# A six-stage Perceiver kernel on Trainium2: first inputs in slices, experts in halves, distances through Ln and Exp

**Trace summary.** The page is one execution under the profiler, slowest core; times in us unless marked ns, Lnnn a source line. Parts: engine busy times, 40 slices in busy tenths (PEclk is TensorE's granted clock), DMA queues, the critical chain, the costliest instruction groups (busy, mean ns, idle before and its releaser), DMA issues.

```text
span 281.1 us, 4096 instructions; the slowest of 8 cores (275.8 to 281.1 us)
## 1 busy us (share of the span) xinstructions
PE 265.9 (95%) x1659; PEld 201.4 (72%) x1659; DVE 129.4 (46%) x244; ACT 112.2 (40%) x236; POOL 28.2 (10%) x37
## 2 busy tenths in 40 slices
PE   5799999999999997979999979999999999999996
PEld 4688898888887886868576566546578895867642
DVE  0659165372466766765036821605133553256411
ACT  1638347373536775656236048512022510113010
POOL 1051000000000000000030000198001000110000
PEclk9999999999999999999999968999999999999999
DMA  6987000000004006936999800600049999986000
GB/s 183 291 201 223 10 0 5 0 0 0 2 0 149 2 0 210 260 129 190 282 155 275 312 25 1 250 14 0 0 62 274 209 264 285 242 316 262 0 2 9
DMA packets 22529, 35.81 MB, mean 127 GB/s; under 512 B 3632, under 2 KB 8768, under 8 KB 22512
## 3 DMA queue, kind: packets, MB, share of 16 engines
q1 hardware_dynamic: 22512, 35.57, 45.1%
HBM read 35.50 MB, written 0.07 MB: 126 GB/s over the span
## 4 chain that ended last, share of the span: by engine, by line
PE 79%; DMA 11%; DVE 6%; ACT 2%; issue 1%; SPq 0%; DVEq 0%; ACTq 0%
PE PS L1129 68%; DMA cw_q<-in_L_xattn_Wq 8%; PE PS L1154 8%; DVE negmax L828 3%; PE PS L1647 3%; DMA wkv_raw<-in_L_xattn_Wk 3%; ACT probs L591 1%; DVE probs_t L838 1%; DVE ot_x L854 0%; SPq L403 0%; ACT c_p L720 0%; DVE c_pt_lo L796 0%; DVE c_max L1027 0%; DVE wkv_lo L796 0%; DVE x_own L1124 0%
## 5 line engine op out<-in xcount | busy, mean ns | idle before, releaser
L796 DVE TENSOR_TENSOR kst<-PS,kst 64x512 fp32r<-64x512 f32 x32 | 22.0, 689 | 27.6 <-ACT kst L549 27.0
L1129 PEld LDWEIGHTS PS<-ident 128*128 128x128 f32 x146 | 20.3, 212 | 7.7 <-issue 5.8
L549 ACT ACTIVATE kst<-PS 64x512 fp32r<-64x512 f32 x32 | 19.0, 594 | 16.7 <-PE PS L1129 16.2
L479 POOL TENSOR_TENSOR rstd<-var_eps,nhalf 128x1 f32<-128x1 f32 (+1 forms) x6 | 3.3, 552 | 208.6 <-DVE var_eps L786 208.6
L1129 PE MATMUL PS<-ident 128*128 128x128 f32 x146 | 22.7, 304 | 1.6 <-POOL ident L482 1.6
L591 ACT ACTIVATE probs<-PS,negmax 128x512 f32<-128x512 f32 x32 | 21.6, 686 | 4.5 <-DVE negmax L831 4.5
L1129 PE MATMUL PS<-ct_hi,wkv_hi 128*128 128x512 f32 x48 | 19.5, 405 | 1.5 <-DVE wkv_lo L796 1.5
L828 DVE TENSOR_REDUCE negmax<-PS 128x1 f32<-128x1024 f32 x16 | 19.4, 1220 | 2.1 <-PE PS L1129 2.0
L1129 PE MATMUL PS<-ct_hi,wkv_lo 128*128 128x512 f32 x48 | 19.2, 399 | 0.0
L1129 PE MATMUL PS<-ct_lo,wkv_hi 128*128 128x512 f32 x48 | 19.2, 399 | 0.0
L1129 PE MATMUL PS<-wkv_hi,ct_hi 128*128 128x512 f32 x48 | 19.1, 397 | 0.0
(11 more groups left out here) (309 smaller groups left out, 488.3 us busy)
## 6 DMA issues: line engine op xcount, KB each, us to landing
e_val<-in_L_ffn_values SPq DMA_DIRECT2D x4, 1024.0 KB, 12.8
ctx_in<-in_ctx SPq DMA_DIRECT2D x4, 768.0 KB, 6.5
cx<-in_ctx SPq DMA_DIRECT2D x1, 3072.0 KB, 21.3
wq_x<-in_L_xattn_Wq SPq DMA_DIRECT2D x1, 1024.0 KB, 14.6
wo_x<-in_L_xattn_Wo SPq DMA_DIRECT2D x1, 1024.0 KB, 5.1
gwv<-in_L_attn_Wv SPq DMA_DIRECT2D x1, 1024.0 KB, 5.7
gwg<-in_L_attn_Wg SPq DMA_DIRECT2D x1, 1024.0 KB, 13.1
gwo<-in_L_attn_Wo SPq DMA_DIRECT2D x1, 1024.0 KB, 15.0
```

Of the source, the lines that this page charges most:

```text
L479: pool.tensor_tensor(rstd[0:rows, :], var_eps[0:rows, :], nhalf[0:rows, :], ALU.pow).then_inc(norm_rstd, 1)
L549: return act.activation(out_ap, in_ap, ACT.Copy, scale=scale)
L796: return dve.tensor_tensor(out_ap, full, high.bitcast(F32), ALU.subtract)
L1129: return pe.matmul(bank_ap, lhsT, rhs, start=first, stop=last)
```

**Starting point.**

- times of two runs: 299.8 and 281.97 us, median 290.88
- profiled execution: 283.24 us; span of its slowest core (2) 281.1 us
- spans of the 8 cores: 277.1, 278.6, 281.1, 276.6, 277.4, 278.7, 278.7, 275.8 us
- TensorE busy on core 2: 265.9 us of 281.1 (95%)
- VectorE, ScalarE, GpSimd busy: 129.4, 112.2 and 28.2 us
- chain that ended last: 79% TensorE, 11% DMA, 6% VectorE, 2% ScalarE

**Task.**

```python
x = x + cross_attention(_layernorm(x), ctx_768, Wq, Wk, Wv, Wo, bo)   # 8 heads of 64, 2048 keys
x = x + gated_linear_attention(_layernorm(x), ...)                    # 16 heads, a scan over rows
x = x + attention_of_the_top_64_rows(_layernorm(x), ...)
x = x + cross_attention_with_one_head(_layernorm(x), ctx_768, ...)
x = x + self_attention(_layernorm(x), w_qkv, b_qkv, w_out, b_out)     # 16 heads of 32, by distance:
    #   scores = dot * dot / (|q|^2 + |k|^2 - 2 dot + 1e-6), minus 1e9 for later rows, softmax, times v
x = x + experts(_layernorm(x), expert_sel, keys, values)              # 16 experts, hidden size 128:
    #   out = sum over e of sigmoid(x . sel_e) * relu(x @ keys_e) @ values_e
```

**Change tried.** Three edits, made together.

**Start.** The first context chunk is loaded as three slices of 128 columns (512 bytes a piece), each with its own semaphore `ctx_first`; Wk's three slices are issued by ScalarE, ahead of its own work, each with its own semaphore `wk_in`; Wv, chunk 1 and then x follow on SP. TensorE gets 14 fillers, turns slice 0, gets 3 more, and turns slice 1 and 2 between the products of the slices before. The first norm moves on VectorE behind the keys of chunk 0 and the low part of chunk 1, and `turn_norm(0, 7)` behind the values of chunk 0.

**Self-attention.** The reciprocal becomes exp(-ln(d)) on ScalarE, in place in `a_inv`, with the table set that has both functions (loaded where `exp_and_others` was). VectorE makes the scores of both pairs; GpSimd's two operations go. The 10 fillers become 2.

**Experts.** The `e_key` product is made in two halves of two experts a group (256 wide, banks 5 and 2), relu and gate, transposes and copies likewise; the `e_val` product in halves of the output columns (banks 7 and 4), and the last additions and the store in halves of columns. The ten fillers there go.

```diff
-            for g in range(NCH):
+            for d in range(KC):
+                src = a["ctx_768"][0, 0:CH, tile_cols(d)].rearrange("(t p) d -> p t d", p=P)
+                sp.dma_start(ctx_in[0][:, :, tile_cols(d)], src).then_inc(ctx_first[d], 16)
+            wide(wkv_raw[:, 1, :, :], a["L0_xattn_Wv"], wv_in)
+            for g in range(1, NCH):
...
-            sp.wait_ge(x_done, 6)
-            sp.dma_start(out, x_own[:, :]).then_inc(out_done, 16)
+            for i, half in enumerate(HALVES):
+                sp.wait_ge(x_done, 6 + i)
+                sp.dma_start(out[:, half], x_own[:, half]).then_inc(out_done, 16)
...
             for d in range(KC):
+                act.dma_start(wkv_raw[:, 0, d, :], a["L0_xattn_Wk"][d * P:(d + 1) * P, :]).then_inc(wk_in[d], 16)
...
+            act.wait_ge(a_ps, ADEN_PS)
+            for pair in PAIRS_OF_TILES:
+                link(act.activation(a_inv[:, pair, :], by_tile(2, KD)[:, pair, :], ACT.Ln))
+                act.activation(a_inv[:, pair, :], a_inv[:, pair, :], ACT.Exp, scale=-1.0).then_inc(ainv_done, 1)
...
-            dve.wait_ge(x_in, 16)
-            norm(0, X[:, :])
             take_weights_lo(1)
             for g in range(NCH):
                 take_keys_lo(g)
+                if g == 0:
+                    take_context_lo(1)
+                    dve.wait_ge(x_in, 16)
+                    norm(0, X[:, :])
...
+                    turn_first(0)
+                    stay_warm(3, 7)
+                    for d in range(KC - 1):
+                        pe.wait_ge(cthi_done, d + 1)
+                        pe.wait_ge(w_hi, d + 1)
+                        for m in range(KD):
+                            mm(PS[:, 3 + m, :], wkv_hi[:, 0, d, tile(m)], ct_hi[:, d, cols], d == 0, False)
+                        turn_first(d + 1)
...
+            expert_hidden(0, 5, range(KD)).then_inc(e_ps, 1)
+            expert_hidden(1, 2, range(KD - 1))
+            turn_hidden(0, 6)
+            expert_hidden(1, 2, range(KD - 1, KD)).then_inc(e_ps, 1)
+            pe.wait_ge(eval_in, 16 * GROUPS)
+            pe.wait_ge(e_act, EHT0_DONE)
+            expert_values(0, 7, range(2))
+            turn_hidden(1, 1)
+            expert_values(1, 4, range(2))
+            pe.wait_ge(e_act, EHT1_DONE)
+            expert_values(0, 7, range(2, EPT)).then_inc(e_ps, 1)
+            expert_values(1, 4, range(2, EPT)).then_inc(e_ps, 1)
+            for half, bank in ((0, 0), (1, 3)):
+                pe.wait_ge(e_dve, EY0_DONE + half)
+                mm(PS[0:OWN, bank, 0:D // 2], fold[:, :], e_y[:, HALVES[half]], True, True).then_inc(e_ps, 1)
```

More of the change, by code:

```diff
@@ L768, in _ @@
             act.activation(e_exp[:, :], PS[:, 6, 0:EPT], ACT.Exp, scale=-1.0).then_inc(e_act, 1)
[L769 to L770 removed]
+            act.wait_ge(e_ps, EHT0_PS)
+            copy(e_ht[:, 0:2, :], by_tile(6, 2)).then_inc(e_act, 1)
+            act.wait_ge(e_ps, EHT1_PS)
+            copy(e_ht[:, 2:4, :], by_tile(1, 2)).then_inc(e_act, 1)
         @block.vector
@@ L1642, in _, with group_mm @@
             pe.wait_ge(e_act, ESELT_DONE)
-            def group_mm(bank, width, lhsT, rhs, slices):
-                for k in range(slices):
+            def group_mm(bank, width, lhsT, rhs, steps, slices):
+                for k in steps:
                     for g in range(GROUPS):
@@ L1659, in _, with expert_hidden @@
-            stay_warm(3, 5)
-            pe.wait_ge(e_act, EHT_DONE)
-            pe.wait_ge(eval_in, 16 * GROUPS)
-            group_mm(7, D, lambda g, i: e_ht[:, i, tile(g, OWN)], lambda g, i: e_val[g][:, i, :], EPT).then_inc(e_ps, 1)
-            stay_warm(4, 5)
-            pe.wait_ge(e_dve, EY_DONE)
-            mm(PS[0:OWN, 0, :], fold[:, :], e_y[:, :], True, True).then_inc(e_ps, 1)
+            def expert_hidden(i, bank, steps):
+                return group_mm(bank, D // 2, lambda g, k: e_xt[:, k, :],
+                                lambda g, k: e_key[:, k, EPT * g + 2 * i:EPT * g + 2 * i + 2, :], steps, KD)
@@ new lines, in turn_hidden, with expert_values @@
+            def turn_hidden(i, bank):
+                pe.wait_ge(e_dve, EH0_DONE + i)
+                for slot in range(2):
+                    ins = turn(PS[:, bank, tile(slot)], e_h[:, 2 * i + slot, :])
+                ins.then_inc(e_ps, 1)
+            def expert_values(half, bank, steps):
+                return group_mm(bank, D // 2, lambda g, i: e_ht[:, i, tile(g, OWN)],
+                                lambda g, i: e_val[g][:, i, HALVES[half]], steps, EPT)
+            group_mm(6, EPT, lambda g, k: e_xt[:, k, :], lambda g, k: e_selt[:, k, tile(g, EPT)], range(KD), KD
+                     ).then_inc(e_ps, 1)
```

121 lines of the change are left out of this document (58 added, 63 removed).

**Predicted.** TensorE carries most of the chain that ended last, so pauses between its products must shrink. Core 5 gains 4.4 - 0.1 + 4.6 = 8.9 us, giving 271.9; plus 2.6 for loss in the middle, 274.5 us (270.5 to 279).

**Outcome.** Run time went down by 3.2%.

The changed kernel takes 273.05 us (median of 11 executions), the kernel before 282.46 us (median of 10, on the same chip). The ratio is 0.968, with a 95% interval from 0.965 to 0.971: faster by 3.2%, where 274.5 us (270.5 to 279) was forecast. The profiled execution took 278.0 us, since one core ends late.

What follows compares the result with a forecast made beforehand.

Steps and rivals of the forecast that it cites:

- First transposes: Start: TensorE begins turning the first context slice at 6.8 us on core 2 and 7.2 on core 5.
- t: Start: time at which TensorE's first transposes begin, put at 6.8 us on core 2 and 7.2 on core 5.
- From t to the last key product: Start: the 36 first products end at t + 11.3, 18.1 us on core 2 and 18.5 on core 5.
- The norm: VectorE behind the keys of chunk 0: norm and TensorE tie at 27.5 us; 0.1 us charged, bounds 0 and 1.
- the rival with a late norm: TensorE waits 1 to 2 us for XN at 27 us, giving 275.5 to 276.5 us; chance 6%.
- Self-attention: Denominators to last maximum: Ln and Exp on ScalarE replace the reciprocals, gain 1.7 us, bounds 1.2 and 1.8.
- Experts: First `e_key` product to end of `x_own`: halves take 9.4 us for 12.28, gain 2.9, bounds 2.2 and 3.2.
- T: Experts: start of the first `e_key` product, 266.78 us in the kernel before.
- The middle: Unchanged stretch between start and self-attention: the unluckiest core loses 0 to 4.6 us, taken as 2.6.
- no loss in the middle: Rival: no core loses time in the unchanged middle, time 271.9 us, range 270.5 to 272.5; chance 10%.
- slices no earlier: Rival at the start: Wk shares the DMA engines, first product at 10.2 to 12.0 us, time about 277.1; chance 15%.
- the clock goes with the fillers: Rival after 254 us: with 18 fillers gone TensorE falls to 1.2 GHz, time 286 us; chance 7%.

Runs made afterwards that it cites:

- the last kernel: Changed kernel with `cw_q` loaded ahead of `cx`, 10 fillers for 12 before `xn_own` is turned, first half of `e_h` turned one step earlier: 272.12 us, ratio 0.961.

**Why the forecast held, step by step.**

The total held with errors on both sides. In the order of the prediction:

- **First transposes.** I put t at 6.8 and 7.2; the cores show 6.24 to 7.68. On five of the eight, the latest among them, the 14 fillers set it, since the slice is there when they end; on three the slice does, by 0.15 to 0.6 us. (In the run without the last fillers the slice set the latest, at 8.1 us.) I had the fillers over at 6.8; they last 4.7 to 6.3 us, so until 7.7 on the latest core, 0.5 more than I had for any.
- **From t to the last key product.** Drawn 11.3, measured 11.65. The first product started at t + 1.96 (drawn 1.9) and slice 2 was turned at t + 6.15 (6.4), but the last 12 products started at t + 8.85 (8.5 + 0.1) and took 2.85 (2.7). Together 0.35 to 0.4 us. With the late start this missed one of my signs of being right: the keys were to be done before 19 us on every core, and on core 5 they are at 19.3.
- **The norm.** Drawn as a tie with 0.1 us to pay: XN at t + 20.7, measured t + 21.0, with TensorE there 0.2 later, since its products ended later too: the tie held because both sides slipped together. It was 0 on core 0, and the rival with a late norm came in only in single cores of other runs, at most 0.9 us. On core 6 of the last kernel the load that makes it late is Wv, where I had looked to x.
- **Self-attention.** Drawn 1.7, measured 1.74. An Ln out of PSUM takes 0.38 us, as the other activation in the earlier trace rows. ScalarE loads its tables five times before and five times after, 1.28 us each, and none of the loads stands here.
- **Experts.** This is the term that was mis-sized: drawn 2.9, measured 2.34. I gave a pair of transposes between the products 0.2 us; from the start of the transposes to the start of the next product it is 0.36 (261.68 to 262.04) and 0.37 (263.68 to 264.05). The rest is handovers: `e_val` starts at T + 4.16 (3.85 drawn), the second `e_y` ends at T + 8.82 (8.3), and `x_own` at T + 9.94 (9.4 drawn).
- **The middle.** Drawn as a loss of 2.6 us on the unluckiest core. In an execution without a long wait for `cw_q` it is 0 to 0.2, so this step failed: the rival "no loss in the middle", which I gave 10%, is what most executions do. A loss as large as I drew does occur, but in a third of the executions (six of 18), and a median does not show it. Its cause, which I had left unnamed, is the order of two loads wherever a trace shows such a core.

Summed anew from the base of 271.9 us: 0.35 for the products, 0.5 for the latest core's start, 0.56 for the experts, less 0.1 for the norm, and less 0.4 since the time here is 1.7 to 1.8 us above the longest span (272.63 and 270.9) where it was 2.1. That gives 272.8, and 273.05 was measured. So the forecast was 1.45 us high: 2.6 too much for the middle, and 1.15 too little for the rest, of which the sum above names 0.9. Its total was near in part by luck, as the largest allowance in it was wrong and the other errors lay on the other side.

Of the rivals, "slices no earlier" fell with the first transposes, which start by 7.7 us on every core, and the first product 2 us behind them, where that rival had 10.2 to 12.0; "the clock goes with the fillers" fell as the granted clock stayed at 1.00 to the end, and the run without the other 31 shows that with none left it does come true.

**What to carry to other kernels.**

A filler is worth the pause that it fills and costs what it outlasts it by, so whoever shortens a chain beside fillers must cut them in the same edit (a gain of 1.74 us was 0.02 with ten left in), and whoever removes them where pauses stay pays with the clock (3.3 us). At the start of a program the first product waits for the smallest set of bytes that was asked for first: cut the request, and don't expect a second issuing engine to help. Order loads by when they are needed, since a late one costs its wait and more at the lower clock behind it (2.0 to 3.3 us of waiting cost 4.7 to 6.0).

**What was not expected of the hardware.**

Fourteen equal fillers, started at 1.59 us on every core, last 4.7 us on one core and 6.3 on another, since the pace doubles at another moment on each; that, and no load, sets the latest core's start in this execution. Cores 4 and 5 of the changed kernel:

```profile
1.59 4.74 PE L1142 MATMUL PS<-ident 128*128 128x128 f32 x28 [1.59 <-POOL ident L489]
1.58 6.26 PE L1142 MATMUL PS<-ident 128*128 128x128 f32 x28 [1.58 <-POOL ident L489]
```

On core 4 the records of the fillers start 0.21 us apart until 4.5 us and 0.11 behind it; on core 5 they are 0.21 apart to the last. The stretches print a granted clock of 1.00 there, but the trace has no clock record for these first microseconds: its first one, at full clock, begins at 4.45 us on core 4 and at 7.62 on core 5. So the fillers ran at the lower level until then, and the 1.00 printed for the start of a program, in the earlier trace rows too, tells nothing. Before the change that record begins at 14.07 us on core 2 and at 17.23 on core 5, where their products gain speed.

The granted clock went to 0.81 in the last stage of two runs, each time on two neighbouring cores, though TensorE had no pause, which no experiment here explains. And two transposes between products of 32 columns take 0.36 us, not the 0.2 that their own work would need.
